# Logit maxima one batch later, an earlier theta load, chunk 2's values copied before the exponential, and the first experts' rows loaded before weights

## The diff under test

VectorE takes the maxima of batch b in iteration b + 6 instead of b + 5 (and the indices and picks one iteration later as well), with four logit buffers instead of three. Theta's load is issued behind the second batch of `x` instead of behind the constants. ScalarE copies the values and gates of chunk 2 before the second half of the counts is read, which is before the exponential. The rows of expert tiles 0 and 1 are loaded in the last batch's chunk 1 instead of chunk 2, and those of each further tile one expert's weights earlier than before.

```diff
-CHOICE_LAG = 5
+CHOICE_LAG = 6
-        logits = [sb(f"logits{u}", [P, CH, E]) for u in range(3)]
+        logits = [sb(f"logits{u}", [P, CH, E]) for u in range(4)]
...
             load_x(1)
+            sp.dma_start(theta_sb[:], theta2).then_inc(theta_loaded, 16)
             sp.dma_start(wcat[:, 2 * D:CAT], wv_router[:, D:D + E]).then_inc(router_loaded, 16)
             load_x(2)
             load_x(3)
             sp.dma_start(cst[:, FIRST_CONSTS:], consts[:, FIRST_CONSTS:]).then_inc(consts_loaded, 16)
-            sp.dma_start(theta_sb[:], theta2).then_inc(theta_loaded, 16)
...
             def first_loads(c):
+                if c == 1:
+                    sp.wait_ge(scattered, 16 * (PT + K * NT))
+                    load_rows(0, 0)
+                    load_rows(0, 1)
                 if c == 2:
                     sp.wait_ge(tiles_ready, 1)
-                    sp.wait_ge(scattered, 16 * (PT + K * NT))
-                    load_rows(0, 0)
                     load_expert(0, 0)
-                    load_rows(0, 1)
+                    load_rows(0, 2)
                     load_expert(0, 1)
...
             for j in range(2, RING):
+                if j + 1 < RING:
+                    load_rows(0, j + 1)
                 load_expert(0, j)
-                load_rows(0, j)
...
             def copy_logits(b):
                 act.wait_ge(router_done, b + 1)
-                wait(act, choices_ready, b - 2)
-                act.copy(logits[b % 3][:], ...
+                wait(act, choices_ready, b - 3)
+                act.copy(logits[b % 4][:], ...
...
                     read_counts(1, 0)
                     read_counts(0, 0)
+            copy_vg(0, 2)
             read_counts(1, 1)
             read_counts(0, 1)
             act.preload_act_table(ACT.Exp)
...
-                        if not (last and c > 1):
+                        if not (last and c > 1 or known(b, 0) and c == 0):
                             copy_vg(b + (c + 2) // CH, (c + 2) % CH)
```

More of the change, by code:

```diff
@@ L790, in copy_logits @@
                 act.wait_ge(router_done, b + 1)
-                wait(act, choices_ready, b - 2)
-                act.copy(logits[b % 3][:], bank[2 + b % 2][:, 0:CH * E].rearrange("p (c e) -> p c e", e=E)
+                wait(act, choices_ready, b - 3)
+                act.copy(logits[b % 4][:], bank[2 + b % 2][:, 0:CH * E].rearrange("p (c e) -> p c e", e=E)
                          ).then_inc(logits_ready, 1)
@@ L938, in group @@
                     for c in range(CH):
-                        op = dve.max_index(top8_at[:, CH * b + c, :], top8[:, CH * b + c, :], logits[b % 3][:, c, :])
+                        op = dve.max_index(top8_at[:, CH * b + c, :], top8[:, CH * b + c, :], logits[b % 4][:, c, :])
                     op.then_inc(choices_ready, 1)
@@ L952, in group @@
                     for c in range(CH):
-                        op = dve.max(top8[:, CH * b + c, :], logits[b % 3][:, c, :])
+                        op = dve.max(top8[:, CH * b + c, :], logits[b % 4][:, c, :])
                     op.then_inc(top8_done, 1)
```

## The computation

```python
xn = layernorm(x)
# attention without softmax, 16 heads of 8
q, k, v = silu(xn @ Wq), silu(xn @ Wk), xn @ Wv
q, k = [t*cos(theta*pos), t*sin(theta*pos)] per head        # 16 features
out = (tril(q @ k.T) @ v) @ Wo * sigmoid(xn @ G1 @ G2)
attn = layernorm(out) * gamma + beta
# mixture of experts: 12 experts, top 3, hidden 512
topw, sel = top_k(xn @ Wg, 3); topw = softmax(topw)
ffn = sum_k topw_k * (gelu(xn @ Wup[e] + bup[e]) @ Wdown[e] + bdown[e])
result = x + attn + ffn
```

## Baseline

| | |
|---|---|
| time, median of 3 | 802.36 us (802.02 to 808.91) |
| profiled execution | 809.83 us, span 808.0 us |
| routing pass and counts | 0 to about 66 us of the span |
| attention chunks | about 66 to 374 us |
| expert tiles | about 374 to 760 us |
| final sums and stores | 760 to 808 us |
| TensorE busy, 66 to 380 us | 296.66 of 314 us |
| TensorE busy, 380 to 760 us | 376.76 of 380 us |
| mean granted TensorE clock | 0.958 |

### One profiled run, no edit

One profiled execution on the slowest core, in us unless ns is written; L12 is line 12 of the kernel. 1 busy time (PEld: TensorE's weight loads), 2 busy tenths in 40 slices (PEclk: granted clock), 3 DMA queues, 4 the chain that ended last, 5 costly groups with the idle time before them and its releaser, 6 DMA issues.

```text
span 808.0 us, 30617 instructions
## 1 busy us (share of the span) xinstructions
PE 723.3 (90%) x10929; PEld 662.4 (82%) x10929; DVE 476.8 (59%) x1500; ACT 370.1 (46%) x992; POOL 475.0 (59%) x586
## 2 busy tenths in 40 slices
PE   3997999999999999997999999999999999999400
PEld 3776888888888888886999999999999999999400
DVE  6979746666666666674345555555454555553386
ACT  5694534544444445543444444444444444444200
POOL 4322577787767777733765666666666666665400
PEclk9996989999999999999999999999999999999855
DMA  7531333323333233327778778888888888887599
GB/s 227 163 114 39 105 89 93 98 76 93 97 90 86 77 92 99 88 71 236 246 244 254 253 254 258 259 256 252 259 254 253 257 255 261 258 257 233 166 379 354
DMA packets 138483, 151.39 MB, mean 187 GB/s; under 512 B 50576, under 2 KB 115232, under 8 KB 138448
## 3 DMA queue, kind: packets, MB, share of 16 engines
q1 hardware_dynamic: 125520, 123.78, 51.7%
q0 software_dynamic: 12928, 27.17, 9.3%
HBM read 111.16 MB, written 39.73 MB: 187 GB/s over the span
## 4 chain that ended last, share of the span: by engine, by line
PE 54%; DMA 18%; SPq 15%; issue 6%; DVE 3%; ACT 2%; POOL 1%; POOLq 0%; DVEq 0%; ACTq 0%
PE bank L747 22%; PE e_banks L736 12%; DMA kept_v<-v_sb 12%; SPq L339 10%; PE bank L736 10%; DMA big<-y_rows 4%; PE e_banks L725 3%; SPq L329 3%; PE e_banks L618 1%; ACT big L780 1%; PE bank L695 1%; PE bank L603 1%; DVE gate_all L1276 1%; PE bank L702 1%; DMA theta_sb<-theta 1%
## 5 line engine op out<-in xcount | busy, mean ns | idle before, releaser
L558 POOL DMA_INDIRECT y_rows<-route_buf,result_at x203 | 197.9, 975 | 58.8 <-issue 56.6
L545 POOL DMA_INDIRECT rows_sorted<-big,pos_slot x192 | 188.2, 980 | 61.5 <-issue 60.6
L747 PEld LDWEIGHTS bank<-ring_w_all,energy_sb 128*128 128x128 f32 x1624 | 197.2, 192 | 4.7
L747 PE MATMUL bank<-ring_w_all,energy_sb 128*128 128x128 f32 x1624 | 199.6, 275 | 0.0
L895 ACT ACTIVATE energy_sb<-e_banks,ring_w_all 128x256 f32<-128x256 f32 (+1 forms) x228 | 94.0, 466 | 113.2 <-PE e_banks L736 112.1
L1240 DVE COPY result_at<-route_buf 128x2 uint32<-128x2 uint32 (+1 forms) x113 | 23.6, 209 | 185.4 <-PE bank L747 185.4
L1097 DVE TENSOR_TENSOR energy_sb<-e_banks,cst 128x640 f32<-128x640 f32 x128 | 99.5, 819 | 50.3 <-PE e_banks L618 50.2
L895 ACT ACTIVATE energy_sb<-bank,ring_w_all 128x256 f32<-128x256 f32 (+1 forms) x224 | 83.2, 434 | 90.6 <-PE bank L736 89.8
L736 PE MATMUL e_banks<-silu,ring_w_all 128*128 128x256 f32 (+1 forms) x456 | 105.4, 374 | 0.0
L736 PE MATMUL bank<-silu,ring_w_all 128*128 128x256 f32 (+1 forms) x448 | 89.3, 342 | 0.0
L736 PEld LDWEIGHTS e_banks<-silu,ring_w_all 128*128 128x128 f32 x456 | 80.8, 190 | 8.4
(11 more groups left out here) (133 smaller groups left out, 927.1 us busy)
## 6 DMA issues: line engine op xcount, KB each, us to landing
ring_w_all<-experts SPq DMA_DIRECT2D x113, 578.0 KB, 4.0
big<-y_rows SPq DMA_DIRECT2D x16, 768.0 KB, 8.2
route_buf<-rows_sorted SPq DMA_DIRECT2D x90, 130.0 KB, 3.8
ring_w_all<-x SPq DMA_DIRECT2D x16, 256.0 KB, 3.5
kept_T<-ring_w_all SPq DMA_DIRECT2D x16, 256.0 KB, 2.1
xt<-kept_T SPq DMA_DIRECT2D x64, 64.0 KB, 2.0
kept_v<-v_sb SPq DMA_DIRECT2D x64, 64.0 KB
vmask<-kept_v SPq DMA_DIRECT2D x256, 16.0 KB
```

What stands on the lines that cost most here:

```text
L545: pool.indirect_dma_start(rows_sorted, bass.IndirectOffsetOnAxis(pos_slot[:, k, t:t + 1], 0), big_rows[:, t, :], None).then_inc(scattered, 16)
L558: pool.indirect_dma_start(y_rows, bass.IndirectOffsetOnAxis(result_at[j][:, c:c + 1], 0), ring_y[j][:, c, :], None).then_inc(y_stored[j], 16)
L747: mm = pe.matmul(bank[6 + j % 2][:, c * D:(c + 1) * D], hid[j % 2][:, f, c * P:(c + 1) * P], ring_w[j][:, W_DOWN + f * D:W_DOWN + (f + 1) ...
```

## Timing with the edit

New time over old: 0.9933, so faster.

The changed kernel took 799.34 us (median of 12 executions, 795.24 to 809.60), the kernel before 803.89 us over the 12 measured beside them. The ratio is 0.9933, 95% interval 0.9903 to 0.9962: 5.4 us less, between 3.1 and 7.8. The forecast was 5.2 us less. The medians are over all executions and lie 4.55 us apart, while a ratio leaves out the slow ones, over 1.5% above the fastest of their kernel; experiment 3's profile alone is of such an execution.

What follows compares the result with a forecast made beforehand. Bounds: ScalarE and VectorE in routing after 31 us, value stores and loads in attention, TensorE in the experts. Terms 1.0 + 0.3 + 0.9 + 3.0 = 5.2 us off 802.4 gave 797.2 us, range 794.0 to 800.8.

Steps and rivals of the forecast that it cites:

- the term for the routing pass: Routing pass: maxima one batch later save ScalarE about 2 us of waits, a longer tail takes some back; net about 1 us.
- the other three: Theta's earlier load 0.3 us, chunk 2's earlier copy 0.9 us, rows ahead of weights before the experts 3.0 us.
- Theta earlier: Start of the angles: theta lands just behind the constants the same VectorE step needs; asking earlier saves perhaps 0.3 us.
- Chunk 2's values earlier: Behind the counts: copying during ScalarE's wait saves 0.46 us and TensorE's 1.88 us wait; counted 0.9 us, VectorE nearly full.
- Border to the experts: Before the expert stage: rows behind one expert's weights end TensorE's 2.93 and 0.52 us waits; 3.0 us net.
- A few tenths: Border to the experts: deduction because the last values' loads now stand behind two row loads; a few tenths of a us.
- The lead: Attention stage: goes at the pace of its value stores and loads and carries the earlier shift along unchanged.
- The way to the other side, 804 us: Attention's end: row loads delay the last values, the loop meets scatters differently, all gain lost; 804 us, no separate chance given.

Runs made afterwards that it cites:

- experiment 3: Changed kernel with the first experts' rows and weights loaded in the old order again, timed against the kernel before: ratio 0.9963 (0.9938 to 0.9987).

## Review

### Why the prediction was right in size and wrong in its parts

**The whole.** 5.2 us less was forecast, 797.2 us; measured were 799.34 us against 803.89 us, 5.4 us less by the ratio (3.1 to 7.8). The level is 2 us above the forecast because the kernel before measured 803.9 us here and not the 802.4 us that the forecast started from. That the size came out is in part luck: the term for the routing pass was too small, and the other three were too large.

**The main cause.** Two parts of the change carry the gain: maxima taken one batch later, and the experts' rows loaded ahead of the weights. The first is shown by profiles: at an equal clock of TensorE the routing pass took 49.4 us instead of 51.8 us from VectorE's first angle step to the read of the second count. The second is shown by profiles and by time. With extra matmuls that brought TensorE to its short durations before the routing pass, the kernel before took 800.95 us, the changed one with the experts' loads in the old order 799.13 us, and the changed one 797.10 us: 1.8 us from all that was changed ahead of the experts, and 2.0 us from the order of the loads (95% intervals 0.1 to 2.8 and 1.3 to 3.3 us). Without the extra matmuls the removal of a single part was too small to time: the changed kernel has 0.9933 of the time before, and it had 0.9920 with the maxima put back, 0.9957 with the copy put back, 0.9963 with the loads put back and 0.9922 with theta put back, each within about 0.3% either way. The 1.5 us between 3.9 and the timed 5.4 lie inside the interval and belong to no part that was found.

**Routing pass, forecast 1.0 us: too small, and it depends on the clock.** The argument was that some 2 us of ScalarE's idle time for GpSimd's shift go and about 1 us comes back in the tail. The mechanism was right, and the first of its two sizes was not. Where TensorE's router matmuls took 0.96 us a batch from 22 us on or earlier, ScalarE's wait for the shift fell from 5.6 and 6.9 us to 2.1 to 3.8 us, and the batches took 3.1 to 3.4 us less; the tail took 0.8 to 1.1 us more, as forecast. From the first angle step to the read of the second count that is 51.8 us with five batches and 49.4 us with six, 2.4 us less. Where they stayed at 1.72 us until 30 or 48 us, TensorE set the pace, and six batches took 0.3 to 0.6 us more than five (53.43 against 53.16, 62.12 and 61.94 against 61.50): there only the added tail is left. The forecast read one profile, with the step at 30 us, as if it were the kernel. The Trainium skill, TensorE: Matmul & The Clock Gate, section "Part 1: The HAM clock gate", says that "the default state is throttled, and activity releases the throttle"; the trace agrees with the first half, with 1.72 against 0.96 us for the same eight matmuls, but 32 us of unbroken work did not release it in the execution with the step at 48 us. The same section says that the number of slow matmuls at the start differs between executions of one kernel; the trace agrees, with the step at 30 and at 48 us in two profiles of the kernel before.

**Theta earlier, forecast 0.3 us: nothing.** The same VectorE step needs the constants, and with theta early they land last. It started at 11.36 us in the mean of four profiles with theta late and at 11.44 us in seven with theta early, and with theta alone put back the kernel still took 0.9922 of the time before. The forecast had seen that both are needed and still counted a part of it.

**Chunk 2's values earlier, forecast 0.9 us: next to nothing.** The transposes lost their 1.88 us wait, as expected, and TensorE then waited 1.98 us for VectorE's state and gate. With the copy put back alone, the stretch from the read of the second count to chunk 3's state matmul took 21.57 us at a mean granted clock of 0.87; with the copy early it took 21.61 us at the same clock, and 22.6 us where TensorE's clock fell again behind the new wait. The kernel before took 21.94 and 21.80 us there, at 0.77 and 0.78, so its 0.2 to 0.3 us more need not be the copy's. With the extra matmuls it was 22.37 us before and 21.43 us changed, the forecast 0.9 us, in one profile each; but the clock was 0.76 and 0.85, so this isn't shown to be the copy's either. The forecast knew that VectorE was nearly full and took off too little for it.

**Border to the experts, forecast 3.0 us net: the mechanism was right, the price too low.** The 2.93 us wait for tile 2's rows is gone, and from the issue of expert 1's weights to the first down matmul it took 7.1 us instead of 10.0 us. But the queue reaches that issue 0.9 us later, since two row loads stand ahead of chunk 63's values; TensorE waited 2.0 to 2.6 us for those in four of five profiles of the new order. "A few tenths" had been allowed. Timed, 2.0 us stay. With the two row loads moved behind the values, TensorE waited 2.6 us for weights instead: in these profiles what is left is the queue's own order. The Trainium skill, DMA: Bandwidth & Descriptors, section "Queues, rings and completion order", says that each engine of the transfers consumes its descriptors in ring order; the trace agrees, since a 130 KB row load behind three experts' weights landed after 6.18 us.

**The lead is not carried along unchanged.** The forecast had the attention stage carry what was gained ahead of it to the end. With the extra matmuls, and set against the first angle step, the changed kernel is 3.3 us ahead at chunk 3 (2.37 in the routing pass, 0.94 behind it), and 1.8 us is what the timed end shows of the parts ahead of the experts. The profiles show where it went: from chunk 3's state matmul to chunk 11's the kernel before took 36.35 us, the changed one 38.75 us and the one with the old order of the loads 39.26 us, and SyncE's queue waited longer for stores of values there (waits from 85 to 130 us, in this sequence):

```profile
SPq L339 <- DMA kept_v<-v_sb: 10.5, 8, 1.6
```

```profile
SPq L339 <- DMA kept_v<-v_sb: 12.8, 8, 3.6
```

```profile
SPq L339 <- DMA kept_v<-v_sb: 13.6, 8, 3.7
```

Without the extra matmuls the same eight chunks took 41.69 and 36.63 us in the kernel before and 36.95 us in the changed one, so this loss isn't shown to belong to the change.

**The way to the other side, 804 us, did not come,** though half of its mechanism did: the last values were pushed past TensorE's need. It was smaller than the gain.

**What stays open.** Why a store of values landed so late behind chunk 3 is one thing. The other is GpSimd's scatters: at the border the queue waited for them for 3.1 us in the kernel before with the extra matmuls and for 1.7 us in the changed one with them, and their last one was issued at 351.53 and 351.36 us, although the changed kernel read the second count 1.9 us earlier (61.24 against 63.16 us). That the scatters take back part of the lead was not isolated.

### What to carry to other kernels

Before a stage's waits are priced, look at the duration of the same small matmuls along it: while they take nearly twice their later length TensorE may be the bound, and then waits elsewhere cost nothing, as here until the step. Where single executions of a kernel spread by more than the change is worth, take the spread away in both kernels, here by some matmuls ahead of the first stage, and time them then. In a queue that works in order, moving one load forward moves all others back, so price the whole list up to the last load that the next stage needs.

### What the hardware showed that was not expected

- TensorE worked without a gap from 16 us on and still kept to the long durations until 30 and 48 us in two executions of one kernel; with 14 small matmuls ahead of the first batch and three wider ones behind it they were short from 11 us on. The read of the second count came at 64.24 and at 72.25 us in those two. Seven of 29 executions of that kernel took over 806 us, up to 812.72 us; none of the 35 of the three kernels with the extra matmuls took over 803.05 us. The step does not set a single execution's time alone: the one with the step at 30 us took 809.83 us and the one with it at 48 us 807.54 us, as their attention stages took 285.4 and 273.5 us.
- The granted clock read 1.00 in stretches in which the same matmuls took 1.72 us and in others in which they took 0.96 us; it read 0.50 only later, from 56 to 60 us of the changed kernel, behind a wait of TensorE. The durations are the safer reading.
- In three profiles SyncE's queue waited at the border for GpSimd's scatters, for 0.8, 1.7 and 3.1 us. Their last was issued between 288 and 290 us behind the read of the second count in all eleven profiles, however long the attention stage took (270.9 to 285.4 us).
